# Norms and weights of the scan stage moved into the FFN stages, products of the steady pairs in other slots, GpSimd ordered behind VectorE in three slots

## The edit

- `Shared` holds the tiles and semaphores that several stages use. `w1` and `w2` stay in one area for both FFNs, and much of what the scan stage needs lies in that area and in `xn`.
- The first FFN loads the convolution and input weights of the scan stage, GpSimd multiplies them there, and the layer norms of sequences 0 to 2 and the RMS norms of sequences 0 and 1 are made between its steps. Sequence 3's norm is made at the start of the scan stage. In 12 of its 128 steps VectorE makes the whole ReLU.
- `inner_silu(1, ...)` stands behind the first scans, no longer ahead of them.
- The last pair of the scan stage loads x back at an earlier place in the queue, makes the layer norms of sequences 0 to 2 for the second FFN, and loads that FFN's weights, which then begins with its logits.
- In the pairs, `out_product` moves from slot 5 to 6, `b_products` from 7 to 9, the second `gate_product` from 9 to 10, `residual` from 6 to 7, and the sums of states are spread otherwise.
- GpSimd waits for `gated_output` in slots 2 and 3 and for `make_delta` in slot 8 before its `times_c`.

```diff
@@ class Ffn: the scan stage's norms in the first FFN @@
+                        if first_ffn and q > S1:                    # TensorE
+                            c, k = q // S1 - 1, q % S1
+                            if k == 9:
+                                scan_mean(c)
+                            if k == 12:
+                                scan_variance(c)
+                            if k == 17 and c < 2:
+                                scan_mean_square(c)
...
+                        if first_ffn and q > S1:                    # ScalarE
+                            c, k = q // S1 - 1, q % S1
+                            if k == 11:
+                                scan_ln_squares(c)
+                            if k == 13:
+                                scan_ln_rstd(c)
+                            if k == 16 and c < 2:
+                                scan_squares(c)
+                            if k == 18 and c < 2:
+                                scan_rstd(c)
...
+                        if first_ffn and q in (3 * S1, 3 * S1 + 8): # GpSimd
+                            layer = (q - 3 * S1) // 8
+                            pool.wait_ge(sh.s_pre, 48)
+                            pool.tensor_tensor(sh.wconv[:, layer, :, :], sh.raw_c[:, layer, :, :],
+                                               sh.raw_x[:, layer:layer + 1, :].broadcast_to([128, KC, EI]), ALU.mult).then_inc(sh.s_w4, 1)
...
+                        if first_ffn and q < QS:                    # VectorE
+                            c, k = q // S1 - 1, q % S1
+                            if k == 10:
+                                scan_centre(c)
+                            if k == 14:
+                                scan_normalise(c)
+                            if k == 20 and c < 2:
+                                scan_normed(c)
...
                 def full_by_vector(q):
-                    return False
+                    return first_ffn and q >= S1 and q % 8 == 1
@@ class Mamba: start, TensorE @@
-                    for c in range(NB):
-                        pe.matmul(ps[:, c, :], ones[:, :], x[:, c, :], start=True, stop=True).then_inc(s_mean, 1)
-                    for c in range(NB):
-                        pe.wait_ge(s_lnsq, c + 1)
-                        pe.matmul(ps[:, c, :], ones[:, :], ln_sq[:, c, :], start=True, stop=True).then_inc(s_lnvar, 1)
-                        if c == 0:
-                            mean_square(0)
-                    pe.wait_ge(s_w, 32)
-                    pe.wait_ge(s_w4, 1)
+                    pe.wait_ge(s_w4, 2)
+                    pe.wait_ge(sh.s_pre, 48)
                     for et in range(ET):
                         inner_taps(0, et, 0, KC)
+                    pe.matmul(ps[:, 3, :], ones[:, :], x[:, 3, :], start=True, stop=True).then_inc(s_mean, 1)
                     dt_c_product(0)
+                    dt_product(0, 0)
+                    dt_product(0, 1)
+                    pe.wait_ge(s_lnsq, NB)
+                    pe.matmul(ps[:, 3, :], ones[:, :], last_sq, start=True, stop=True).then_inc(s_lnvar, 1)
                     b_products(0)
-                    mean_square(1)
-                    for et in range(ET):
-                        dt_product(0, et)
...
@@ class Mamba: slots, TensorE @@
-                    summed = {9: (0, 4), 10: (4, 7), 11: (7, 12), 13: (12, 14), 15: (14, 16)}
-                    summed_late = {0: (16, 20), 1: (20, 32)}
+                    summed = {10: (0, 2), 11: (2, 8), 13: (8, 11), 15: (11, 14)}
+                    summed_late = {0: (14, 19), 1: (19, 32)}
...
-                            if more and k == 2:
+                            if more and k == (2 if i else 3):
                                 dt_c_product(n)
...
-                            if i and k == 5:
+                            if i and k == 6:
                                 out_product(i - 1)
                             if more and k == 6:
                                 dt_product(n, 1)
-                            if more and k == 7:
-                                b_products(n)
                             if more and k == 8:
                                 gate_product(n, 0)
                             if more and k == 9:
+                                b_products(n)
+                            if more and k == 10:
                                 gate_product(n, 1)
...
+                            if not more and k in (11, 12):
+                                second_mean(k - 11)
+                            if not more and k in (14, 15):
+                                second_variance(k - 14)
@@ class Mamba: slots, GpSimd @@
+                            if i and k in (2, 3):
+                                pool.wait_ge(s_yg, (i - 1) * ET + k - 1)
+                            if more and k == 8:
+                                pool.wait_ge(s_delta, n * ET + ET)
                             times_c(i, c, et)
@@ class Mamba: slots and end, VectorE @@
-                    inner_silu(1, 0)
...
                             if more and k == 0:
-                                inner_silu(n, 1)
+                                inner_silu(n, 1 if i else 0)
+                            if i == 0 and k == 1:
+                                inner_silu(1, 1)
...
-                            if i and k == 6:
+                            if i and k == 7:
                                 residual(i - 1)
...
-                            if not more and k in (10, 12, 13):
-                                add_x({10: 0, 12: 1, 13: 2}[k])
+                            if not more and k in (9, 10, 11):
+                                add_x(k - 9)
+                            if not more and k in (11, 12):
+                                second_centre(k - 11)
+                            if not more and k == 15:
+                                second_normalise(0)
...
                     for k in (UN - 2, UN - 1):
                         reduce_states(PAIRS - 1, k)
+                    second_normalise(1)
+                    second_centre(2)
                     for et in range(ET):
                         gated_output(PAIRS - 1, et)
+                    second_normalise(2)
                     residual(PAIRS - 1)
                     add_x(NB - 1)
@@ class Mamba: the queue of transfers @@
+                            if c == 4 and i + 1 == PAIRS:
+                                sp.wait_ge(s_yg, i * ET)
+                                sp.dma_start(x[:, 0:2, :], dram["x_scratch"][:, 0:2, :]).then_inc(s_xd, 16)
+                                sp.dma_start(xb[2], dram["x_scratch"][:, 2:4, :]).then_inc(s_xd, 16)
...
-                    sp.wait_ge(self.s_xst, 16 * NB)
-                    sp.wait_ge(s_scan, (PAIRS - 1) * UN + UN // 2)
-                    sp.dma_start(x_back, dram["x_scratch"]).then_inc(s_xd, 16)
+                    sp.wait_ge(s_scan, (PAIRS - 1) * UN + UN // 2 + 2)
+                    for e in range(E):
+                        for m in range(2 if e < 4 else 1):
+                            at = slice(e * FT, (e + 1) * FT)
+                            sp.dma_start(sh.w[:, m, at, :], dram[f"w{m + 1}"][:, at, :]).then_inc(sh.s_w2[m if e == 0 else 1 + e.bit_length()], 16)
```

More of the change, by code:

```diff
@@ L60, with __init__, sb, sem @@
 COL_OUT, NW_OUT = columns(PACK_OUT)
+class Shared:
+    def __init__(self, nc, ctx):
+        def sb(name, shape):
+            return ctx.enter_context(nc.sbuf_tensor(name, shape, F32))
+        def sem(name):
+            return ctx.enter_context(nc.semaphore(name))
+        self.x = sb("x_res", [D, NB, L])
+        self.a = sb("a", [D, NB, L])
+        self.ones = sb("ones", [128, 128])
+        self.ident = sb("ident", [128, 128])
+        self.w = sb("w", [128, 2, S1, 128])
+        self.xn = sb("xn", [D, NB, L])
+        self.b1 = sb("b1", [128, S1])
+        self.b2 = sb("b2", [D, E])
+        self.wr = sb("wr", [D, E])
+        self.br = sb("br", [128, E])
+        self.hbr = sb("half_br", [128, E])
+        self.eps = sb("eps", [128, 1])
+        self.norm_w = sb("norm_w", [128, NL])
+        area = self.w[:, :, :, :].rearrange("p m s d -> p (m s d)")
+        spare = self.xn[:, :, :].rearrange("p c t -> p (c t)")
+        at = 0
+        self.wconv = area[:, at:at + NL * KC * EI].rearrange("p (l k e) -> p l k e", k=KC, e=EI)
+        at += NL * KC * EI
+        self.w_in = area[:, at:at + NL * NW_IN].rearrange("p (l c) -> p l c", l=NL)
+        at += NL * NW_IN
+        self.raw_c = area[:, at:at + NL * KC * EI].rearrange("p (l k e) -> p l k e", k=KC, e=EI)
+        self.sg1 = area[:, at:at + L]
+        self.delta = area[:, at + L:at + 3 * L].rearrange("p (e t) -> p e t", t=L)
+        self.dtc = area[0:CH + NS, at + 3 * L:at + 4 * L]
+        at += 4 * L
+        self.aexp = area[:, at:at + NL * ET * NS].rearrange("p (l n) -> p l n", l=NL)
+        at += NL * ET * NS
+        xr1 = area[:, at:at + KC - 1 + L]
+        at = S1 * 128 + 16 * 128
```

(79 more changed lines are left out.)

332 lines of the change are left out of this document (182 added, 150 removed).

## What the kernel has to compute

```python
x = x + 0.5 * ffn(layernorm(x))          # 8 experts, 128 -> 512 -> 128, entmax gates
x = x + mamba(layernorm(x))              # 2 layers
x = x + 0.5 * ffn(layernorm(x))          # the same weights as the first FFN

def ffn(x):
    gates = entmax_bisect(x @ Wr + br)                        # 8 gates of each token
    h = relu(einsum('td,edf->etf', x, W1) + b1[:, None, :])
    y = einsum('etf,efd->etd', h, W2) + b2[:, None, :]
    return einsum('etd,te->td', y, gates)

def mamba_layer(x):                                           # x = x + block(rmsnorm(x, norm_w))
    xb, z = split(in_w @ x)                                   # 2 x 256 channels
    xb = silu(causal_conv4(xb) + conv_b)
    delta, B, C = split(x_proj @ xb)                          # 8, 16, 16
    delta = softplus(dt_w @ delta + dt_b)
    v = 0.6 * v + delta * B * xb                              # scan over the tokens, 16 states of each channel
    h = exp(-delta * exp(a_log)) * h + v
    y = sum_n(h * C) + dp * xb
    return out_w @ (y * silu(z))
```

## Baseline

| what | value |
|---|---|
| three runs | 1102.75, 1114.53, 1117.04 us (median 1114.53) |
| the profiled execution's own time | 1108.45 us, with a span of 1106.7 us |
| busy share of the span | PE 92%, DVE 70%, ACT 66%, POOL 60% |
| 60 to 205 us (first FFN) | PE busy 145.00 of 145.00, DVE 64.17, ACT 122.89, POOL 66.75, granted clock 1.00 |
| first FFN's last product ends | 216.7 us |
| scan stage starts; its first scan | 219.7 us; 279.76 us |
| 490 to 560 us (steady pairs) | DVE busy 64.22 of 70.00, PE 63.94, ACT 47.33, POOL 57.25, granted clock 0.88 |
| `delta<-delta,u` (L1216), 430 to 718 us | 1402 ns each on VectorE; `delta<-delta,sg` 1191 ns; the same operation 690 ns ahead of the first scan |
| second FFN's first instruction | 893.4 us |

### One profiled run, no edit

The page is one execution under the profiler, slowest core; times in us unless marked ns, Lnnn a source line. Parts: engine busy times, 40 slices in busy tenths (PEclk is TensorE's granted clock), DMA queues, the critical chain, the costliest instruction groups (busy, mean ns, idle before and its releaser), DMA issues. The chain is left out here.

```text
span 1106.7 us, 11503 instructions
## 1 busy us (share of the span) xinstructions
PE 1015.5 (92%) x3344; PEld 574.2 (52%) x3344; DVE 777.7 (70%) x988; ACT 734.1 (66%) x1424; POOL 661.8 (60%) x566
## 2 busy tenths in 40 slices
PE   8999999887899699799899997997889779999998
PEld 3447878632255255354453453553434434477786
DVE  4624444533799989899899899898987857244444
ACT  4468988759966656667558568565650044688886
POOL 0254444320789769778788698797788501544443
PEclk9899999986879789799798698896977789999999
DMA  6220203031112112112111121121112042202030
GB/s 196 77 76 1 87 1 96 13 100 44 39 58 76 40 39 77 53 44 76 40 58 58 39 76 59 39 76 55 42 68 72 33 153 77 76 2 86 1 96 10
DMA packets 28415, 66.66 MB, mean 60 GB/s; under 512 B 5344, under 2 KB 5600, under 8 KB 28096
## 3 DMA queue, kind: packets, MB, share of 16 engines
q1 hardware_dynamic: 28352, 65.92, 17.9%
HBM read 63.42 MB, written 2.49 MB: 60 GB/s over the span
## 5 line engine op out<-in xcount | busy, mean ns | idle before, releaser
L1304 DVE TENSOR_TENSOR_SCAN h<-decay,ps_m 128x1024 f32<-128x1024 f32 x128 | 292.6, 2286 | 6.5 <-issue 2.3
L831 PE MATMUL ps_m<-g,su 80*128 80x512 f32 x512 | 279.1, 672 | 19.0 <-DVE h L1304 12.0
L439 POOL TENSOR_TENSOR hidden_low_f<-hidden_f,hidden_high_f 128x512 fp32r<-128x512 f32 x96 | 124.5, 1297 | 164.6 <-ACT hidden_f L399 164.6
L1007 ACT ACTIVATE decay<-delta,aneg 128x256 f32<-128x256 f32 x512 | 211.9, 495 | 6.3 <-DVE delta L1216 5.5
L1137 POOL TENSOR_TENSOR hc_for_vector<-h,cb 128x1024 f32<-128x1024 f32 x80 | 193.0, 2412 | 18.7 <-DVE u L1225 13.7
L831 PEld LDWEIGHTS ps_m<-g,su 80*128 80x128 f32 x512 | 104.5, 214 | 144.4 <-issue 127.0
L537 DVE TENSOR_TENSOR hidden_low_f<-ps_f,hidden_high_f 128x512 fp32r<-128x512 f32 x96 | 66.4, 692 | 141.0 <-ACT ps_f L396 140.9
L1108 POOL TENSOR_TENSOR g<-kern,bt 64x512 f32<-64x512 f32 x128 | 139.2, 1088 | 16.0 <-ACT bt L974 13.2
L1018 ACT ACTIVATE su<-ps_m 64x256 f32<-64x256 f32 x64 | 24.0, 375 | 178.1 <-PE ps_m L824 101.9
L1137 POOL TENSOR_TENSOR hc_for_pe<-h,cb 128x1024 f32<-128x1024 f32 x48 | 119.2, 2483 | 5.5
L433 POOL TENSOR_TENSOR w_low_f<-w_f,w_high_f 128x512 fp32r<-128x512 f32 x32 | 39.5, 1292 | 102.0 <-DVE gates_f L502 102.0
(11 more groups left out here) (156 smaller groups left out, 1711.5 us busy)
## 6 DMA issues: line engine op xcount, KB each, us to landing
cb<-c_scratch SPq DMA_DIRECT2D x64, 512.0 KB, 3.6
gates_spread_f<-g_scratch SPq DMA_DIRECT2D x64, 256.0 KB, 4.8
w_f<-in_w SPq DMA_DIRECT2D x32, 256.0 KB, 6.3
x_res<-in_x SPq DMA_DIRECT2D x4, 256.0 KB, 3.6
x_scratch<-x_res SPq DMA_DIRECT2D x4, 256.0 KB, 4.8
decay<-in_conv_w SPq DMA_DIRECT2D x1, 1024.0 KB, 7.6
decay<-x_scratch SPq DMA_DIRECT2D x1, 1024.0 KB, 6.6
out_x<-a SPq DMA_DIRECT2D x4, 256.0 KB, 4.5
```

The costliest lines, as they stand in the source:

```text
L439: pool.tensor_tensor(hl[:, q % RING, :], hf[:, q % RING, :], hh[:, q % RING, :].bitcast(F32), ALU.subtract)\
L831: mm = pe.matmul(ps[:, 2 * et + b, :], su[c % 2][:, et * 128:(et + 1) * 128], g[c % 2][:, b * NS // 2:(b + 1) * NS // 2, :], start=True, s ...
L1007: act.activation(decay[:, half, et, :, n, :], delta[:, et, half * HL:(half + 1) * HL].rearrange("p (c t) -> p c t", t=CH), ACT.Exp, scale= ...
L1304: dve.tensor_tensor_scan(h[un % HR][:, :, :].rearrange("p n t -> p (n t)"), decay[:, half, et, ch, :, :].rearrange("p n t -> p (n t)"), ps ...
```

## A guess before measuring

Bounds: TensorE in the first FFN (145.00 of 145.00 us), VectorE in steady pairs (64.22 of 70), a serial chain between stages. Sum: -28 - 18 + 7 - 7 + 3 - 8 = -51 us, from 1114 to about 1062 us, range 1040 to 1088.

## Timing with the edit

New time over old: 0.9698, so faster.

The changed kernel takes 1074.95 us (median of 4 runs, 1068.86 to 1080.5) against 1113.03 us for the kernel before; the ratio is 0.9698, with a 95% interval from 0.9645 to 0.9752.

What follows compares the result with a forecast made beforehand.

Steps and rivals of the forecast that it cites:

- the pairs: Steady pairs of the scan stage: ordering waits save 4 us in each of seven pairs, 28 us in all.
- the boundaries: First FFN, start of the scan stage, end and second FFN: terms -18, +7, -7, +3 and -8 us.
- The collision and its size: Steady pairs: GpSimd's `times_c` holds up VectorE's predicated copy and gating steps, 5 to 6 us a pair, removed by the waits.
- The products in other slots: Steady pairs: no term; shorter slots meet the same TensorE work, so only 4 us a pair was counted.
- The start of the scan stage: Norms leave, 12 us; second mean square and SiLU of pair 1 leave the chain, about 6: 18 us saved.
- The first FFN: First FFN: eight more products of about 0.9 us on its full TensorE, 7 us lost.
- The end: End of the scan stage: 6.94 us wait for x goes; three centrings and normalisings on VectorE cost 2 to 4 us.
- The second FFN: Second FFN: first hidden product about 7 us sooner after its start, two variance products leave: 8 us saved.

## Looking back

### Why the prediction was right on the total, and wrong on terms of it

The prediction said 1062 us (1040 to 1088) where 1113 to 1115 had been, and the kernel took 1074.95: faster as forecast, inside the range, by 38 us instead of about 51. The main cause of the gain is the ordering of GpSimd behind VectorE's steps in three slots: without those waits the changed kernel took 1111.77 us, no faster than before. The boundary work brings about 20 us on its own (1092.03 us with only that, and an interval of 7 to 32 us), and the other slots of the products cost 7.5 to 20 us.

The prediction put 28 us on the pairs (one layer of one sequence each, 16 slots long) and 23 on the boundaries. By the medians the pairs gave 17 us (1092.03 to 1074.95) and the boundaries 20, so the 13 us that are missing lie almost all in the pairs.

- **The collision and its size: right.** The step said that the predicated copy (2.82 us) and the gating products (1.71 us on average) are held up by GpSimd's `times_c`, that 5 to 6 us a pair lie in it and that 28 us of it would arrive over seven pairs. VectorE's busy time fell from 795.8 to 762.3 us when the waits were put in, 33.5 us or 4.8 a pair, and the time fell by 37 us (25 us with the products in their slots of before). Copy and gating product are down at 0.74 and 0.69 us, and a smaller gating step of 128 columns went from 1.62 to 0.35 us on average. The step read the 1.71 us as both products of a pair held up by 1.0 us each; they were one of 2.73 us and one of 0.69, which adds up to the same. The steps that stretch are all steps whose two tensor inputs lie in SBUF, while `a<-a,ps_m`, with one in PSUM, took 0.66 to 0.68 us beside the same GpSimd work. The Trainium skill says this in "SBUF — State Buffer", section "Who interferes with whom": a VectorE instruction with two SBUF inputs contends with a GpSimd instruction that reads SBUF, and one with at most one does not, outside the 2-port modes. The trace agrees, at 2.73 us overlapped and 0.69 us alone for the gating product with its two SBUF inputs.
- **The products in other slots: the step that failed.** The sum had no term for them; it spoke only of shorter slots that meet the same TensorE work. Without the waits the other slots cost 19.7 us (1092.03 to 1111.77 us), nearly all of it in pairs 1 to 6 (458.4 to 478.5 us). With the waits they cost 7.5 us by the medians of 1067.43 and 1074.95 us, whose intervals overlap; the traces put 6.0 us into pair 0 (79.2 against 73.2 us) and 1.8 us into pairs 1 to 6, and pair 7 gives 2.7 back. Part of the cost is a new collision. `residual`, moved into slot 7, pushes a softplus step with two SBUF inputs to where `times_c` starts, and that step takes 2.85 us; it took 0.82 us with neither the moves nor the waits, 2.84 us with the moves but no waits, and 1.18 us with only `out_product` and `residual` back in place. In exchange the moves saved VectorE 10 us of waiting for TensorE in about six pairs (47.0 to 36.6 us), so in the steady pairs the two nearly cancel. Which of the other moved products costs the 6 us of pair 0 stays open; slots 9 and 10, where two of them now stand, hold 4.1 us of it.
- **Why a pair did not shrink by what VectorE saved.** In the profiled execution pairs 1 to 6 lost 16.1 us and not the 24 that 4 us a pair would have given. VectorE had 3 to 5 us less to do in a pair, but waits for TensorE took up to 3 us more of it. TensorE runs out of work in slot 4, idles for 2.61 us, is granted 0.50 of its clock from there to about 528 us, and needs 3.75 instead of 1.88 us for a slot's products, so that slot 6 grew from 6.0 to 8.0 us. That the missing input was GpSimd's chunk kernel is not the cause: with it made ahead of the waits TensorE idled for 2.17 us on the scan instead, the clock fell as well, and the kernel took 1085.87 us. That the low clock is what lengthens slot 6 is read from these rows; no run changed the clock alone. With the products in their slots of before the stretch at 0.50 began in slot 6 and lasted into slot 8, and slot 6 took 6.1 us.
- **Pair 0: not foreseen.** It grew by 11.5 us. With the products in their slots of before it took 73.2 us, so 6.0 of them come from the slots. The other 5.5 come from the boundary work, as pair 0 took the same 73.2 us with that work alone. The SiLU of pair 1, which left the chain ahead of the first scan, now stands in slots 0 and 1, so part of the saving there was only moved. The 5.5 us were not taken apart further.
- **The start of the scan stage: mis-sized.** Forecast 18 us saved, measured 13.6, and with the 5.5 us that the same work gives back in pair 0 it is worth 8. The chain up to the first scan (224.8 to 271.22 us) ran with a mean granted clock of 0.68; the same stage of before (219.7 to 279.76 us) had 0.77. What the clock cost there was not measured.
- **The first FFN: right.** Forecast 7 us more for eight products on its full TensorE, measured 5.1.
- **The end: the wait went, its worth was smaller.** The forecast was that the 6.94 us wait for x goes and 2 to 4 us of norms come in. The wait is gone, and pair 7 with the tail lost 6.6 us. But with the boundary work alone they lost only 1.1 (86.8 to 85.7 us), so most of the 6.6 comes from what changed inside the pair. The second FFN lost 8.3 us where 8 was forecast, and 9.4 with the boundary work alone: that step was right.

### What to carry to other kernels

When two engines stretch each other, look at each slow instance for a partner that overlaps it, and price the cure by the busy time that falls away. Then ask of every other move in the same change whether it shifts a step onto the partner: here a 0.66 us step moved one slot later cost 2 us a pair in that way, and the semaphore waits in other slots did not prevent it. A saving on the fullest engine of two nearly full ones need not arrive whole: here a gap of 2.61 us on TensorE was followed by some 10 us at a granted clock of 0.50 and a wait of 3.03 us on VectorE. And price a reordering of products by itself: together with a good change its cost is invisible, and only a kernel for each combination of the two changes showed it, 20 us without the waits.

### What the runs showed of the hardware that was not expected

- VectorE's stretched step ends about 0.55 us after GpSimd's: 0.69 us alone, 2.73 and 2.85 us when begun 0.36 and 0.05 us after GpSimd's instruction of 2.54 and 2.35 us. That is as if it did nearly all its work after the other had ended.
- The engine that is held depends on which begins. In the kernel before, a VectorE step that began 0.15 us ahead of `times_c` took its 0.69 us, and `times_c` took 2.76 us. One softplus step began 0.02 to 0.03 us behind `times_c` in five pairs: in four VectorE took 0.68 us and `times_c` 2.91, in the fifth VectorE took 2.87 us and `times_c` 2.34. So such an overlap costs GpSimd some 0.5 us or VectorE some 2 us. The lines are of the timeline of before.

```profile
535.99 0.69 DVE L1216 TENSOR_TENSOR delta<-delta,sg 128x512 f32<-128x512 f32 x1
536.14 2.76 POOL L1137 TENSOR_TENSOR hc_for_pe<-h,cb 128x1024 f32<-128x1024 f32 x1
...
531.47 0.68 DVE L1202 SCALAR_TENSOR_TENSOR line<-quad,line 128x512 f32<-128x512 f32 x1
531.45 2.91 POOL L1137 TENSOR_TENSOR hc_for_pe<-h,cb 128x1024 f32<-128x1024 f32 x1
...
375.20 2.87 DVE L1202 SCALAR_TENSOR_TENSOR line<-quad,line 128x512 f32<-128x512 f32 x1
375.17 2.34 POOL L1137 TENSOR_TENSOR hc_for_pe<-h,cb 128x1024 f32<-128x1024 f32 x1
```

- The same loop fell into two patterns from pair to pair without any change of its input sizes: without the waits pairs 1 to 5 took 78.0 to 78.1 us at a granted clock of 0.85 or 82.3 to 82.4 us at 0.79, in turn. In the changed kernel a pair took 72.34 us at 0.91 and 75.53 us at 0.86, with the same 66.3 to 66.7 us of VectorE's work.
